# Layer 0 attention of a two-layer block: grouped PV units, and score tiles over the whole TensorE array

## Chip, cores and metric

The kernel runs on one NeuronCore of a Trainium2 chip. The metric is the device time of one execution in microseconds (us). The profile is one execution taken by the hardware profiler; its times are in us from the start of its span.

## What is computed

The reference normalizes x (4 sequences of 1024 tokens, 128 features), runs an attention layer (layer 0) and a routed feed-forward gate beside it, multiplies the two, adds the product to x, and repeats this with a causal attention and a mixture of experts (layer 1). The part that matters here is layer 0's attention. It has 16 query heads and 4 key/value heads of width 64, and its softmax is taken separately over every chunk of 64 keys:

```
scores = einsum('bhqd,bhckd->bhcqk', q, kc) * scale        # c: 16 chunks of 64 keys
w = softmax(scores, axis=-1)
chunk_out = einsum('bhcqk,bhckd->bhcqd', w, vc)
combined = (chunk_out * sum_w).sum(axis=2)
out = combined / (total + 1e-09)
out @ w_o.T
```

A maximum and a sum are therefore needed for each query and each chunk, 16 of each.

## The kernel before, in words

Every engine has a hand-written order, and the engines meet only through semaphores. Layer 0's attention is a loop over **128 slots**. A slot is one head for 512 of the 1024 queries (`SLOTS`, `head_of`); 32 slots make one sequence. Heads 2k and 2k+1 form pair k. All engines walk the same index h, and each works at an offset of a few heads, so one iteration of TensorE's loop (L1223 on) mixes these pieces:

- **Score tiles**, `scores(h, t)` (L1129 to L1139), for head h+2 (t = 1, 2, 3) and head h+3 (t = 0). One tile has 128 queries against all 1024 keys and lands in two PSUM banks (0 and 1). There is only one such buffer: a tile waits on `s_max` until VectorE has read the tile before it. The tile is two matmuls of 512 keys each. L1138 takes rows 0 to 63 of the array, L1139 rows 64 to 127 with a copy of the leading halves of the keys in `far_keys`; both have a contraction of depth 64.
- **Maxima**, `maxima(h, t)` on VectorE (L792): one reduction per score tile. When a head's four tiles are done, TensorE turns the result (`turn_maxima`, L1149, called **tm** below) into PSUM bank 7, and ScalarE copies it out (`max_rows`, L530, four pieces).
- **Turned scores**, `turned_scores(h, u)` (L1161 and L1162, called **ts0 to ts7**), eight units per head, each two full-array matmuls of 512 columns, into PSUM banks 2 and 3 in turn. Unit u waits on `e_ready`, that is on the exponential of unit u-2 (`exps`, ScalarE L539, called exp0 to exp7).
- **Chunk sums**: GpSimd adds the eight exponentials (L409), TensorE reduces them (`sum_chunks`, L1174), VectorE inverts them (`invert`, L800), TensorE spreads the inverses (`spread_inverse`, L1184), and VectorE multiplies the exponentials (`normalize(h, 0..3)`, L806, four a head).
- **PV**, `products(k, u)` (L1196): one unit u of pair k. Its two heads use the two column halves of the array, and the eight units accumulate in PSUM bank 4. `quarter(h, q)` places four single units in a slot: after tm, after the chunk sums, after ts5 and after ts7. ScalarE empties the bank (`output`, L564), and `project_output` (L1213) follows in an odd slot, between ts1 and ts2.
- **Projections into bank 7**: `queries(h)` (L1124) in even slots, and `project_shared(h)` in some odd slots: a half of a key head (L1108) or a value head (L1113), by the table `SHARED`. Per sequence that is 8 key halves and 4 value heads. Both stand before the tile t = 0 of head h+3. ScalarE copies queries out with two copies (`whole_queries`, L509 and L510). A key half is copied by L549, L552 and, for the second half, L551 (the copy into `far_keys`), and VectorE then subtracts (`keys_rest`, L784). tm of the next slot uses bank 7 as well, and `bank_free` makes it wait for these copies.

ScalarE's order in a slot is exp0, `max_rows(h+1)`, exp1, `q_leading(h+3)` (two casts, L519 and L520), exp2 to exp5, `output` in even slots, exp6, `whole_queries` in even slots, `copy_shared`, exp7. VectorE's order is in `for h in range(-11, SLOTS + 6)` (L821): maxima t = 0, normalize(h-2, 2), maxima 1, invert(h-1), normalize(h-2, 3), maxima 2, normalize(h-1, 0), maxima 3, `keys_rest`, normalize(h-1, 1). Between maxima 2 and normalize(h-1, 0) some slots carry an extra operation: slots 13 to 15 of the first three sequences convolve the next one (`convolve`, L768 and L773), and slot 19 of each adds a finished half to x (`add_gated`, L813 and L816; slot 3 of the next sequence carries it too).

TensorE's order around the change is

```
turned_scores(h, 0); turn_maxima(h + 1); quarter(h, 0); scores(h + 2, 1); turned_scores(h, 1)
[odd h: project_output]; turned_scores(h, 2); sum_chunks(h - 1); quarter(h, 1); scores(h + 2, 2)
turned_scores(h, 3); turned_scores(h, 4); spread_inverse(h - 1); scores(h + 2, 3); turned_scores(h, 5)
quarter(h, 2); turned_scores(h, 6); [queries]; [project_shared]; scores(h + 3, 0); turned_scores(h, 7); quarter(h, 3)
```

Of the kernel before, what the change touches and what calls it, by code (L numbers as in the profile page):

```python
# [11 lines left out]
P = 128  # L12
BANK = 512
# [5 lines left out]
def gated_layers(nc, x_in, w_q, w_k, w_v, w_o, w_kgen, b_kgen, w_conv, b_conv,  # L19
# [3 lines left out]
    D = 64  # L23
# [25 lines left out]
    with ctx:  # L49
# [166 lines left out]
        fourth_region = flat2[:, 0:T * BANK].rearrange("p (u q) -> p u q", q=BANK)  # L216
        V = flat2[:, T * BANK:T * BANK + NKV * T * D].rearrange("p (g u d) -> p g u d", g=NKV, d=D)
        outs = flat2[:, 12 * BANK:14 * BANK].rearrange("p (a q) -> p a q", a=2)
        far_keys = flat2[:, 14 * BANK:16 * BANK].bitcast(F16).rearrange("p (g k) -> p g k", g=NKV)
        q_whole = flat2[:, 14 * BANK:16 * BANK].rearrange("p (a q) -> p a q", a=2)  # L220

        hmids = [w.rearrange("p (f t) -> p f t", f=F0 // P) for w in (spare, flat2[:, 0:F0 // P * S])]
# [230 lines left out]
        def _(act):  # L453
# [87 lines left out]
            def copy_shared(h):  # L541

                what, b, g, i = shared_of(h)
                if what == "key":
                    cols = slice(i * BANK, (i + 1) * BANK)
                    act.wait_ge(k_psum, (b * NKV + g) * W1B + i + 1)
                    if b:
                        act.wait_ge(st_psum, ((b - 1) * 2 * NH + NH + 4 * g + 4) * U)
                    nc.scalar.copy(kst[:, g, cols], ps[:, 7, :])  # L549
                    if i:  # L550
                        nc.scalar.copy(far_keys[D:P, g, :], ps[D:P, 7, :])  # L551
                    nc.scalar.copy(kst2[0:D, g, cols], ps[0:D, 7, :]).then_inc(k_hi, 1)  # L552
                else:
                    act.wait_ge(v_psum, b * NKV + g + 1)
                    if b:
                        act.wait_ge(pv_psum, ((b - 1) * NH + NH // 2 + 2 * g + 2) * U)
                    nc.scalar.copy(V[:, g].rearrange("p u d -> p (u d)"), ps[:, 7, :]).then_inc(v_ready, 1)
# [125 lines left out]
        def _(dve):  # L683
# [137 lines left out]
            for h in range(-11, SLOTS + 6):  # L821
# [4 lines left out]
                    normalize(h - 2, 2)  # L826
                if more:
                    maxima(h + 2, 1)
                if late:
                    invert(h - 1)  # L830
                if later:
                    normalize(h - 2, 3)
                if more:
                    maxima(h + 2, 2)
                if h % 2 and pair_left(h) is not None and pair_left(h) % (NH // 2) == NH // 2 - 1:
# [172 lines left out]
        def _(pe):  # L1008
# [119 lines left out]
            def scores(h, t):  # L1128

                b, head, g, half = head_of(h)  # L1130
                i, cols = q_place(h)
                if t == 0:
                    pe.wait_ge(q_hi, h + 1)
                    pe.wait_ge(k_ready, (b * NKV + g + 1) * W1B)
                if h or t:
                    pe.wait_ge(s_max, h * HALF + t)
                tile = slice(cols.start + t * P, cols.start + (t + 1) * P)
                nc.tensor.matmul(ps[:, 0, :], qhi[i][0:D, tile], kst[0:D, g, 0:BANK], start=True, stop=True)  # L1138
                nc.tensor.matmul(ps[:, 1, :], qhi[i][D:P, tile], far_keys[D:P, g, :], start=True, stop=True).then_inc(s_psum, 1)  # L1139

            def turn_maxima(h):

# [41 lines left out]
                    last = nc.tensor.matmul(ps[:, 5, j * P:(j + 1) * P], row_chunks[:, j, :], zinv[:], start=True, stop=True)  # L1184
                last.then_inc(zb_psum, 1)

            def products(k, u):

                b, head, g, half = head_of(2 * k)
                if u == 0:  # L1190
                    pe.wait_ge(v_ready, b * NKV + g + 1)
                    if k:
                        pe.wait_ge(o_ready, k)
                pe.wait_ge(p_ready, (2 * k + 1) * 4 + u // 2 + 1)
                for m in range(2):
                    last = nc.tensor.matmul(ps[m * D:(m + 1) * D, 4, :], V[:, g, u, :], weights_of(2 * k + m)[:, u, :],  # L1196
                                            start=(u == 0), stop=(u == U - 1))
                last.then_inc(pv_psum, 1)

            def quarter(h, q):  # L1200

                k, u = (h // 2 - 2, 5 + q) if h % 2 == 0 and q < 3 else (h // 2 - 1, 0 if h % 2 == 0 else 1 + q)
                if 0 <= k < SLOTS // 2:
                    products(k, u)

            def project_output(k):

# [15 lines left out]
            for h in range(-11, SLOTS + 6):  # L1223
# [2 lines left out]
                    turned_scores(h, 0)  # L1226
                if 0 <= h + 1 < SLOTS:
                    turn_maxima(h + 1)
                quarter(h, 0)
                if more:  # L1230
                    scores(h + 2, 1)
                if here:
                    turned_scores(h, 1)
                if h % 2 and pair_left(h) is not None:
                    project_output(pair_left(h))
                if here:
                    turned_scores(h, 2)
                if late:
                    sum_chunks(h - 1)
                quarter(h, 1)  # L1240
                if more:
                    scores(h + 2, 2)
                if here:
                    turned_scores(h, 3)
                    turned_scores(h, 4)
                if late:
                    spread_inverse(h - 1)
                if more:
                    scores(h + 2, 3)
                if here:  # L1250
                    turned_scores(h, 5)
                quarter(h, 2)
                if here:
                    turned_scores(h, 6)
                if pair_asked(h) is not None:
                    queries(h)
                if shared_of(h) is not None:
                    project_shared(h)
                if 0 <= h + 3 < SLOTS:
                    scores(h + 3, 0)  # L1260
                if here:
                    turned_scores(h, 7)
                quarter(h, 3)


            norm_pe(1)
# [240 lines left out]
```

## Time and profile before

| what | value |
|---|---|
| median of 3 runs | 3059.29 us (3054.16 to 3062.78) |
| the profiled execution's own time | 3056.32 us |
| its span | 3054.5 us |
| mean granted TensorE clock | 0.962 of full speed |
| TensorE matmul busy | 2800.0 us, 92% of the span |
| VectorE busy | 2228.9 us, 73% |
| ScalarE busy | 1801.6 us, 59% |
| GpSimd busy | 1339.6 us, 44% |

Slots 0 to 127 take the stretch from about 170 to 1800 us of the span; layer 1 and its feed-forward gate follow. A row of the timeline gives start, duration, engine, line, operation, operands, the part of the array (rows*columns) and the shape; a bracket at its end gives the idle time of the engine before it and what ended it. Matmuls overlap in a pipeline, so what one costs is read from the start of one to the start of the next, not from its duration. `PE` is TensorE's matmuls, `PEld` its weight loads.

### The profile page before, as it was taken

The page shows a single profiled execution, that of the slowest core. Times are in us where ns is not written, and L with a number is a line of the kernel's source. Part 1 is how long each engine was busy: PE and PEld are TensorE (multiplying, and loading weights), DVE is VectorE, ACT ScalarE, POOL GpSimd, SP SyncE. Part 2 cuts the span into 40 slices and gives each one's busy share as a digit, 9 for nine tenths or more (in the row PEclk, how much of TensorE's full clock was granted, in tenths as well). Part 3 has the DMA queues.
Part 4 walks back from the last instruction along what each step waited for, and adds up shares of the span by engine and source line. Part 5 has one row for each costly group of instructions (what it writes and reads, how often), then busy time and mean ns, then how long its engine had stood idle before and what let it go on. Part 6 is the DMA issues. An engine that isn't in the chain of part 4 may idle for free.

```text
span 3054.5 us, 52922 instructions
## 1 busy us (share of the span) xinstructions
PE 2800.0 (92%) x17488; PEld 1433.7 (47%) x17488; DVE 2228.9 (73%) x3234; ACT 1801.6 (59%) x3510; POOL 1339.6 (44%) x1186
## 2 busy tenths in 40 slices
PE   5879999999999999999999976999979989899898
PEld 3523333333333333333333334777747746667567
DVE  5068887888878888878888865888857557466475
ACT  4356566666566665666666634888855445445454
POOL 1067787777877777877778850000010000000000
PEclk9889999999999999999999985999989999999899
DMA  3000000000000000000000001000000000000000
GB/s 87 1 1 1 1 1 1 1 1 1 1 1 1 1 1 1 1 1 1 1 1 1 1 8 55 1 0 0 0 1 1 1 7 0 7 0 0 7 0 7
DMA packets 25276, 15.42 MB, mean 5 GB/s; under 512 B 7821, under 2 KB 23201, under 8 KB 25121
## 3 DMA queue, kind: packets, MB, share of 16 engines
q1 hardware_dynamic: 25120, 13.43, 1.7%
q8 instruction: 88, 1.44, 0.2%
q14 instruction: 68, 0.55, 0.1%
HBM read 11.33 MB, written 2.10 MB: 4 GB/s over the span
## 4 chain that ended last, share of the span: by engine, by line
PE 77%; DVE 15%; issue 5%; ACT 2%; POOL 0%; DVEq 0%; POOLq 0%; ACTq 0%
PE ps L1196 13%; PE ps L1161 8%; PE ps L1426 7%; PE ps L1162 6%; PE ps L1138 4%; PE ps L1184 4%; DVE big L806 4%; PE ps L1358 3%; DVE negm L792 3%; DVE negm L957 2%; PE ps L1367 2%; PE ps L1213 2%; PE ps L1320 2%; PE ps L1322 2%; PE ps L1321 2%
## 5 line engine op out<-in xcount | busy, mean ns | idle before, releaser
L409 POOL TENSOR_TENSOR att_t<-att_t,big 128x512 f32<-128x512 f32 x768 | 983.7, 1281 | 132.2 <-ACT big L539 62.5
L539 ACT ACTIVATE big<-ps 128x512 f32<-128x512 f32 x1024 | 596.6, 596 | 529.8 <-PE ps L1162 523.1
L792 DVE TENSOR_REDUCE negm<-ps 128x16 f32<-128x1024 f32 x512 | 623.2, 1217 | 141.5 <-PE ps L1139 135.1
L806 DVE TENSOR_TENSOR big<-big,ps 128x1024 f32<-128x1024 f32 x512 | 613.7, 1200 | 27.8 <-PE ps L1184 27.0
L1196 PE MATMUL ps<-big 128*64 128x512 f32 x2048 | 556.3, 623 | 0.7 <-ACT big L564 0.7
L1161 PE MATMUL ps<-qhi,kst 128*128 128x512 f16 x1024 | 398.5, 389 | 0.1
L1162 PE MATMUL ps<-q,kst 128*128 128x512 f16 x1024 | 390.6, 381 | 0.0
L654 ACT ACTIVATE big<-ps 128x512 f32<-128x512 f32 (+3 forms) x384 | 168.1, 489 | 250.9 <-PE ps L1397 188.6
L1426 PEld LDWEIGHTS ps<-vbd,big 128*128 128x128 f32 x2304 | 285.3, 193 | 41.6 <-issue 29.0
L436 POOL COPY wq_dup<-wt 128x64 f32 (+1 forms) x32 | 7.6, 236 | 676.8 <-PE ps L1358 676.7
L1426 PE MATMUL ps<-vbd,big 128*128 (+1 forms) x2304 | 295.9, 275 | 0.0
L1161 PEld LDWEIGHTS ps<-qhi,kst 128*128 128x128 f16 x1024 | 98.8, 96 | 359.4 <-issue 219.6
L409 POOL TENSOR_TENSOR att_t<-big 128x512 f32<-128x512 f32 x128 | 165.2, 1291 | 218.9 <-ACT big L539 218.1
L1138 PE MATMUL ps<-kst,qhi 64*128 64x512 f16 x512 | 200.9, 392 | 57.8 <-DVE negm L792 56.0
L957 DVE TENSOR_REDUCE negm<-ps 128x1 f32<-128x128 f32 (+7 forms) x256 | 191.8, 749 | 45.5 <-PE ps L1370 42.9
L1138 PEld LDWEIGHTS ps<-kst,qhi 64*128 64x128 f16 x512 | 47.4, 93 | 362.2 <-issue 265.2
L1139 PE MATMUL ps<-big,qhi 64*128 64x512 f16 x512 | 201.3, 393 | 0.0
L397 POOL TENSOR_TENSOR q<-big,qhi 64x512 f16<-64x512 f32 x128 | 147.2, 1150 | 111.1 <-ACT qhi L520 111.1
L427 POOL MEMSET kst<- 64x2048 f16 x1 | 2.3, 2283 | 423.1 <-DVE big L917 423.1
L1196 PEld LDWEIGHTS ps<-big 128*64 128x64 f32 x2048 | 102.6, 135 | 172.3 <-issue 169.1
L800 DVE RECIPROCAL zinv<-ps 128x128 f32<-128x128 f32 x128 | 122.2, 955 | 79.8 <-PE ps L1174 75.2
L1320 PE MATMUL ps<-vbd,big 128*128 128x128 f16 x1024 | 178.1, 219 | 1.2 <-DVE big L901 1.1
(211 smaller groups left out, 5077.6 us busy)
## 6 DMA issues: line engine op xcount, KB each, us to landing
x_sb<-in_L_attn_hidden_states SPq DMA_DIRECT2D x4, 512.0 KB, 6.2
big<-in_L_ffn_W SPq DMA_DIRECT2D x8, 256.0 KB
big<-in_L_ffn_w SPq DMA_DIRECT2D x1, 2048.0 KB, 8.3
out_x<-x_sb SPq DMA_DIRECT2D x4, 512.0 KB, 3.2
big<-in_L_attn_Wqkv SPq DMA_DIRECT2D x1, 768.0 KB, 7.6
big<-in_L_attn_w_q SPq DMA_DIRECT2D x1, 512.0 KB, 7.3
big<-in_L_attn_w_o SPq DMA_DIRECT2D x1, 512.0 KB, 5.4
vcur<-in_positions SPq DMA_DIRECT2D x2, 256.0 KB, 3.9
```

The source lines that it names most:

```text
L409: last = nc.gpsimd.tensor_tensor(w, e[:, 0] if u == 1 else w, e[:, u], ALU.add)
L539: nc.scalar.activation(weights_of(h)[:, u, :], ps[:, 2 + u % 2, :], ACT.Exp).then_inc(e_ready, 1)
L792: nc.vector.tensor_reduce(negm[h % 2][:, t, 0:16], s_ps.rearrange("p (u c r) -> p c u r", u=U, c=NCH), mybir.AxisListType.XY, ALU.max, neg ...
L806: nc.vector.tensor_tensor(e, e, ps[:, 5, :].unsqueeze(1).to_broadcast([P, 2, BANK]), ALU.mult).then_inc(p_ready, 1)
L957: nc.vector.tensor_reduce(negm1[:, t % HALF, :], s_ps[:, 0:(t + 1) * P], AX, ALU.max, negate=True).then_inc(s1_max, 1)
L1138: nc.tensor.matmul(ps[:, 0, :], qhi[i][0:D, tile], kst[0:D, g, 0:BANK], start=True, stop=True)
L1139: nc.tensor.matmul(ps[:, 1, :], qhi[i][D:P, tile], far_keys[D:P, g, :], start=True, stop=True).then_inc(s_psum, 1)
L1161: nc.tensor.matmul(dst, kst[:, g, u * P:(u + 1) * P], qhi[i][:, cols], start=True, stop=False)
L1162: nc.tensor.matmul(dst, kst2[:, g, u * P:(u + 1) * P], q2[i][:, cols], start=False, stop=True).then_inc(st_psum, 1)
L1196: last = nc.tensor.matmul(ps[m * D:(m + 1) * D, 4, :], V[:, g, u, :], weights_of(2 * k + m)[:, u, :], start=(u == 0), stop=(u == U - 1))
L1320: nc.tensor.matmul(dst, hi, w_hi, start=(f == 0), stop=False)
L1426: last = nc.tensor.matmul(ps[:, 4 + t % 2, 0:D + 1], big1[:, half, blk, bass.ds(t % HALF * P, P)], v1[:, bass.ds(h, 1), blk, :].rearrange( ...
```

## The change

Score tiles use the whole array: both matmuls of a tile take all 128 rows (`qhi`, whose upper 64 rows repeat the lower ones, against `kst`, whose lower 64 rows hold the leading halves of the keys and whose upper 64 rows hold their remainders). `far_keys` and its copy go. The PV units of a pair are taken two at a time: a slot has two groups of two units, one behind score tile 1 and one behind score tile 3. In an odd slot units 0 to 3 of pair (h-3)/2 run, in the even slot after it units 4 to 7. `project_output` moves to between ts3 and ts4, score tile 3 moves behind ts5, and the tile t = 0 of head h+3 moves ahead of `queries` and `project_shared`. On VectorE, normalize(h-2, 3) moves ahead of invert(h-1).

```diff
@@ layout @@
-        far_keys = flat2[:, 14 * BANK:16 * BANK].bitcast(F16).rearrange("p (g k) -> p g k", g=NKV)
@@ ScalarE, copy_shared @@
-                    if i:
-                        nc.scalar.copy(far_keys[D:P, g, :], ps[D:P, 7, :])
@@ VectorE loop @@
+                if later:
+                    normalize(h - 2, 3)
                 if late:
                     invert(h - 1)
-                if later:
-                    normalize(h - 2, 3)
@@ TensorE, scores @@
-                tile = slice(cols.start + t * P, cols.start + (t + 1) * P)
-                nc.tensor.matmul(ps[:, 0, :], qhi[i][0:D, tile], kst[0:D, g, 0:BANK], start=True, stop=True)
-                nc.tensor.matmul(ps[:, 1, :], qhi[i][D:P, tile], far_keys[D:P, g, :], start=True, stop=True).then_inc(s_psum, 1)
+                for c in range(W1B):
+                    last = nc.tensor.matmul(ps[:, c, :], qhi[i][:, cols.start + t * P:cols.start + (t + 1) * P],
+                                            kst[:, g, c * BANK:(c + 1) * BANK], start=True, stop=True)
+                last.then_inc(s_psum, 1)
@@ TensorE, products @@
-            def products(k, u):
+            def products(h, i):
+                k, first = (h - 3) // 2 if h % 2 else (h - 4) // 2, (0 if h % 2 else 4) + 2 * i
+                if not 0 <= k < SLOTS // 2:
+                    return
...
+                for u in range(first, first + 2):
...
-            def quarter(h, q):
-
-                k, u = (h // 2 - 2, 5 + q) if h % 2 == 0 and q < 3 else (h // 2 - 1, 0 if h % 2 == 0 else 1 + q)
-                if 0 <= k < SLOTS // 2:
-                    products(k, u)
@@ TensorE loop @@
-                quarter(h, 0)
                 if more:
                     scores(h + 2, 1)
+                products(h, 0)
                 if here:
                     turned_scores(h, 1)
-                if h % 2 and pair_left(h) is not None:
-                    project_output(pair_left(h))
-                if here:
                     turned_scores(h, 2)
                 if late:
                     sum_chunks(h - 1)
-                quarter(h, 1)
                 if more:
                     scores(h + 2, 2)
                 if here:
                     turned_scores(h, 3)
+                if h % 2 and pair_left(h) is not None:
+                    project_output(pair_left(h))
+                if here:
                     turned_scores(h, 4)
                 if late:
                     spread_inverse(h - 1)
+                if here:
+                    turned_scores(h, 5)
                 if more:
                     scores(h + 2, 3)
-                if here:
-                    turned_scores(h, 5)
-                quarter(h, 2)
+                products(h, 1)
                 if here:
                     turned_scores(h, 6)
+                if 0 <= h + 3 < SLOTS:
+                    scores(h + 3, 0)
                 if pair_asked(h) is not None:
                     queries(h)
                 if shared_of(h) is not None:
                     project_shared(h)
-                if 0 <= h + 3 < SLOTS:
-                    scores(h + 3, 0)
                 if here:
                     turned_scores(h, 7)
-                quarter(h, 3)
```

## Rows read from the trace of the kernel before

**Rows 1.** The page: the chain that ended last, by engine.
```profile
PE 77%; DVE 15%; issue 5%; ACT 2%; POOL 0%; DVEq 0%; POOLq 0%; ACTq 0%
```

**Rows 2.** Waits of TensorE's matmuls, slots 1 to 124: us, times, longest.
```profile
PE ps L1138 <- DVE negm L792: 48.5, 41, 2.1
```

**Rows 3.** Stretches, tm to tm: length; busy us of PE, PEld, DVE, ACT, POOL; clock.
```profile
980.46:1006.12 25.66, 24.64 (x127) 8.72 (x126) 20.95 (x20) 16.38 (x33) 20.30 (x17) 1.00 0.00 1
1006.12:1032.50 26.38, 24.84 (x128) 8.72 (x126) 20.96 (x20) 17.06 (x34) 19.98 (x17) 1.00 0.00 1
1032.50:1057.90 25.40, 25.40 (x141) 10.29 (x140) 21.94 (x21) 16.01 (x32) 19.94 (x17) 1.00 0.00 1
1709.02:1732.89 23.87, 23.74 (x125) 8.37 (x124) 20.35 (x19) 15.42 (x31) 19.98 (x17) 1.00 0.01 1
748.42:850.97 102.55, 95.03 (x497) 33.50 (x496) 89.75 (x78) 61.67 (x124) 82.94 (x66) 1.00 0.00 1
```

**Rows 4.** Timeline of TensorE's matmuls, beginning of an even slot.
```profile
1046.08 0.27 PE L1149 MATMUL ps<-ident,negm 128*128 128x128 f32 x1
1046.28 1.08 PE L1196 MATMUL ps<-big 128*64 128x512 f32 x4
1047.29 0.39 PE L1138 MATMUL ps<-kst,qhi 64*128 64x512 f16 x1
...
1047.62 0.39 PE L1161 MATMUL ps<-qhi,kst 128*128 128x512 f16 x1
...
1048.06 0.38 PE L1161 MATMUL ps<-qhi,kst 128*128 128x512 f16 x1
...
1048.58 0.43 PE L1174 MATMUL ps<-att_t,chunk_rows 128*32 128x128 f32 x8
1048.94 1.08 PE L1196 MATMUL ps<-big 128*64 128x512 f32 x4
```

**Rows 5.** Timeline of TensorE at the loop's end: two PV units back to back.
```profile
1798.24 1.94 PE L1196 MATMUL ps<-big 128*64 128x512 f32 x8
```

**Rows 6.** Timeline around a key half, all engines.
```profile
989.90 1.02 PE L1108 MATMUL ps<-vcur,wk_dup 128*128 128x512 f32 x2
...
992.05 0.69 DVE L784 TENSOR_TENSOR kst<-ps,kst 64x512 f16<-64x512 f32 x1 [2.00 <-ACT kst L552]
...
993.91 1.22 DVE L792 TENSOR_REDUCE negm<-ps 128x16 f32<-128x1024 f32 x1
...
995.19 0.39 PE L1138 MATMUL ps<-kst,qhi 64*128 64x512 f16 x1 [0.74 <-DVE negm L792]
```

**Rows 7.** Timeline of the same slot: from ts1 to the weight load of ts4.
```profile
995.51 0.39 PE L1161 MATMUL ps<-qhi,kst 128*128 128x512 f16 x1
...
996.15 0.60 ACT L539 ACTIVATE big<-ps 128x512 f32<-128x512 f32 x1 [1.06 <-PE ps L1162]
...
997.26 0.62 ACT L520 CAST qhi<-big 64x512 f16<-64x512 f32 x1
...
997.90 0.60 ACT L539 ACTIVATE big<-ps 128x512 f32<-128x512 f32 x1
...
998.55 0.10 PEld L1161 LDWEIGHTS ps<-qhi,kst 128*128 128x128 f16 x1 [0.28 <-ACT big L539]
```

**Rows 8.** Timeline: a projection of queries, the second copy out of it, the next tile.
```profile
1002.86 1.02 PE L1124 MATMUL ps<-hcur,wt 128*128 128x512 f32 x2
...
1003.81 0.39 PE L1138 MATMUL ps<-kst,qhi 64*128 64x512 f16 x1
...
1004.52 0.59 ACT L510 ACTIVATE big<-ps 64x512 f32<-64x512 f32 x1
```

**Rows 9.** Timeline of TensorE: a long wait in a convolving slot, and what follows.
```profile
1185.93 0.58 PE L1138 MATMUL ps<-kst,qhi 64*128 64x512 f16 x1 [2.13 <-DVE negm L792]
...
1189.34 0.39 PE L1161 MATMUL ps<-qhi,kst 128*128 128x512 f16 x1
```

**Rows 10.** A stretch of 3 us right behind that wait, columns as in the stretches above.
```profile
1186.00:1189.00 3.00, 3.00 (x8) 0.46 (x7) 3.00 (x3) 0.60 (x1) 2.10 (x3) 0.50 0.00 0
```

More of the change, by code:

```diff
@@ L1185, in spread_inverse @@
                 last.then_inc(zb_psum, 1)
-            def products(k, u):
+            def products(h, i):
+                k, first = (h - 3) // 2 if h % 2 else (h - 4) // 2, (0 if h % 2 else 4) + 2 * i
+                if not 0 <= k < SLOTS // 2:
+                    return
                 b, head, g, half = head_of(2 * k)
[L1190 to L1198, printed above, removed]
-            def quarter(h, q):
-                k, u = (h // 2 - 2, 5 + q) if h % 2 == 0 and q < 3 else (h // 2 - 1, 0 if h % 2 == 0 else 1 + q)
-                if 0 <= k < SLOTS // 2:
-                    products(k, u)
+                for u in range(first, first + 2):
+                    if u == 0:
+                        pe.wait_ge(v_ready, b * NKV + g + 1)
+                        if k:
+                            pe.wait_ge(o_ready, k)
+                    pe.wait_ge(p_ready, (2 * k + 1) * 4 + u // 2 + 1)
+                    for m in range(2):
+                        last = nc.tensor.matmul(ps[m * D:(m + 1) * D, 4, :], V[:, g, u, :], weights_of(2 * k + m)[:, u, :],
+                                                start=(u == 0), stop=(u == U - 1))
+                    last.then_inc(pv_psum, 1)
             def project_output(k):
```

## Prediction

> **What bounds the kernel now.** I read the chain that ended last first: TensorE holds 77% of it, VectorE 15% [rows 1]. Layer 0's attention is over half of the span, so I cut that loop from tm to tm. In a pair of slots with a value head TensorE shows no idle time; in a plain pair it lacks 0.13 us of 23.87, in the two kinds of key pair 1.0 and 1.5 us [rows 3]. The loop is thus a TensorE stream with short waits; the largest group is score tiles that wait for VectorE's maxima, 48.5 us in 41 waits [rows 2]. What counts is therefore how long TensorE's stream becomes, and which wait the new order opens. An engine with slack (VectorE 20 us in a pair, ScalarE 15, GpSimd 20 [rows 3]) can still set a wait, because all orders are fixed.
>
> **TensorE's stream.** *PV.* A single unit takes 1.01 us to the next instruction [rows 4]. Two units back to back last 1.94 instead of 1.08 us [rows 5], so a second unit in a group adds 0.86 and a group takes 1.87. Each change between whole and split array adds about 0.09 ahead of the split part: ts2 to the chunk sums takes 0.52, ts0's two matmuls 0.44 (1047.62 to 1048.06) [rows 4]. Four units with three entries of their own (the fourth comes from the chunk sums, split already) cost 4 x 1.01 + 3 x 0.09 = 4.31; two groups with two entries cost 2 x 1.87 + 2 x 0.09 = 3.92. Saved: 0.4 us a slot.
>
> *Scores.* A half-depth tile takes 0.33 us to ts1 [rows 4], and two of the four in a slot are entered from a whole-array instruction, 0.09 each: 4 x 0.33 + 0.18 = 1.5. A full-depth tile is two matmuls like a turned score's: 0.43, in all 1.73, with no change of the array to either side. Added: about 0.25. Weight loads stay under matmuls, as for turned scores.
>
> The stream gets 0.15 us shorter a slot, 0.3 a pair; over 63 pairs that is only 19 us. The rows show no chunk sums followed by a whole-array tile; I take the 0.36 of the change into PV [rows 4], with 0.1 either way as bounds.
>
> *A rule against this.* That a tile's price hardly moves follows from the rows: 0.33 us for the half-depth pair, of which 0.1 is the change of the array. The Trainium skill (TensorEngine Tiling (Array Packing), Performance Considerations) advises row tiling for a contraction of at most 64, which this change gives up. By that rule alone each tile would pay for a second matmul. It is a rival below, worked out from rows.
>
> **The waits of the new order.** I lay each engine's order out by hand from rows. A tile's second matmul now starts 0.22 later; ts1 to exp1 takes 0.64 [rows 7] and is the same pattern, so a reduction can start 0.65 after its tile. It takes 1.22, and the next tile follows 0.06 behind its end [rows 6]: tile to tile at least 1.92.
>
> 1. *tm behind queries (every odd slot).* Queries take 0.95 with the change of the array behind them, 0.86 without; their second copy ends 2.25 after their start (1002.86 to 1005.11) [rows 8]. Before, tile 0, ts7, a PV unit and ts0 stood between them and tm. Now it is ts7 and ts0: tm is due 0.86 + 0.43 + 0.43 = 1.72 after queries and may go at 2.3. **0.6 us.**
> 2. *Tile 1 behind tile 0 (even slots).* Between them stand ts7, ts0 and tm (0.11), no PV unit any more: due after 0.43 x 3 + 0.11 = 1.41, allowed after 1.92. **0.5 us** in plain pairs. A value projection covers it. In odd slots wait 1 does.
> 3. *ts4 behind exp2 (even slots).* ts4 waits for exp2, which stands on ScalarE behind exp1 and both casts of `q_leading`. From ts1 to ts4's weight load this takes 3.04, and before it just fitted: TensorE had a PV unit in between and ended up 0.28 late on the load only [rows 7]. Now ts1, ts2, chunk sums, tile 2 and ts3 give 0.44 + 0.52 + 0.36 + 0.44 + 0.43 = 2.19. **0.85 us.** In odd slots `project_output` (0.89 by eight matmuls of 0.11) now stands there and covers it.
> 4. *Tile 1 behind a key half.* VectorE's order puts `keys_rest` and a normalize ahead of the next reduction. From the key projection's start to `keys_rest` takes 2.15, to the reduction 4.02, to the next tile 1 5.29 [rows 6]. Before, tile 0, ts7, two PV units, ts0 and tm lay in between. Now it is only 0.86 + 0.43 + 0.43 + 0.11 = 1.83. **3.45 us**, wait 2 included. Both key halves cost this; without the copy into `far_keys` the second half loses the extra 0.7 us that rows 3 show (26.38 against 25.66).
>
> The swap of normalize and invert costs nothing: invert waits for the chunk sums, which now come over 3 us behind tile 1, and normalize fits in between; if that cover fell away it would be at most one normalize, 1.1 us. Dropping the `far_keys` copies is in item 4. No transfer is touched.
>
> **The sum.** The table `SHARED` leaves 27 key pairs, 15 value pairs and 20 without, among slots 1 to 124. Plain pair: 23.7 - 0.3 + 0.6 + 0.5 + 0.85 = 25.35, that is +1.5, x 20 = 30 us. Value pair: 25.4 - 0.3 + 0.6 + 0.85, +1.15, x 15 = 17. Key pair: stream 24.6 - 0.3 + 0.6 + 0.85 + 3.45 = 29.2 against a mean of 26.0, +3.2, x 27 = 86. Something comes back: the eight slots with `convolve` and `add_gated` took 102.55 [rows 3], 7 us over four plain pairs, because VectorE was late for tile 0. Tile 0 now lies behind a whole PV group, and most of that delay is hidden: -6 in each of three sequences, -18.
>
> *The clock.* A wait of 2.13 us in one convolving slot ended with the granted clock at 0.50, that is 1.2 GHz [rows 9, 10]; a tile, a turned score and a PV unit then took 3.41 us (1185.93 to 1189.34), where the same three take 0.33 + 0.44 + 0.09 + 1.01 = 1.87 [rows 4]: 1.54 lost. The stretch of rows 3 with waits of that kind kept 1.00, so such a wait does it sometimes. The new ones are half as long again, broken only by tm: I take nine in ten of 27 and 1.5 us each, +37; bounds 0 and 42. The Trainium skill (TensorE: Matmul & The Clock Gate, HAM oscillation) says that waits between bursts throttle the array again each time. By that rule the clock falls 27 times, 42 us.
>
> Total: 30 + 17 + 86 - 18 + 37 = +152. The profiled execution's 3056.3 (3 us under the median shown) becomes **3208 us**, 5% slower.
>
> **Rivals.**
> - *The waits, but the clock holds* (tm in the middle is enough): 3208 - 37 = **3171**. For it: rows 3's eight slots at 1.00. Against it: rows 9, 10.
> - *TensorE stays the bound, faster.* If the copies, casts and reductions keep ahead, only the stream moves: 3056 - 19 = **3037**; if the 48 us of old waits went too, 2989. It decides at wait 3: exp2 must come within 2.19 us of ts1. Rows 7 speak against it: exp1, two casts and exp2 are a chain of their own that already touched ts4.
> - *The tiles pay in full.* If changes of the array cost nothing where split parts meet, or a full-depth tile can't hide its loads, the row tiling's loss counts whole: 0.22 x 512 = 113, a quarter of it hidden because tile 1 waits anyway: 3208 + 85 = **3293**. Rows 4 and 5 speak against it.
> - *Half of it.* The engines settle in another phase and the four waits (0.6 x 62 + 0.5 x 20 + 0.85 x 62 + 3.45 x 27 = 193 us) shrink by half; the clock then holds: 3208 - 97 - 37 = **3074**. Each wait was laid out from a chain seen in the rows, which speaks against it.
>
> A measurement of this kernel can tell 0.3% (9 us) from no change.
>
> **How the numbers follow.** Forecast 0.57 (own range 3170 to 3250), clock holds 0.2, half of it 0.09, TensorE bound and faster 0.08, tiles in full 0.06. The waits were taken to 0.1 us, over 62 pairs and four waits some 25 us either way. The range 3072 to 3280 takes in the first three with these bounds and leaves out the faster rival and the full price, 0.14 together. Of the half case a small part would end within 0.3%. Faster 0.08, same 0.02, slower 0.90.
>
> **What would show it.** Right: tm idle about 0.6 us in odd slots, put down to L510; ts4's load waiting for exp2 in even slots only; L784 or the reduction behind it ending waits of 3 us after each key half; plain pairs of 25.3 us; a falling clock in key pairs; PV in groups of eight instructions and 1.94 us. Wrong: no idle TensorE around ts4, or pairs under 23.9 us, would mean that the chains overlap better than I laid them out; a score tile over 0.55 us to its neighbour would mean that I mispriced it.

## The result, and the profile after

The changed kernel takes **3180.8 us** (median of 4 runs, 3177.1 to 3183.9) against 3058.5 for the kernel before: a ratio of 1.0399, interval 1.0381 to 1.0418, or 122 us more. Its profiled execution took 3183.9 us, 127.6 more than the profiled one before.

Where the time came from is seen by cutting layer 0's loop from tm to tm as in [rows 3], for every pair of slots. From slot 1 to slot 125 the loop grew from 1588.7 to 1707.9 us, by 119; the start took 7 us more and what lies behind the loop 1 us. By kind of pair:

| pairs, slots 1 to 124 | number | before, us | after, us | difference | forecast |
|---|---|---|---|---|---|
| with a key half | 27 | 704.5 | 810.6 | +106 | +123 (86 + 37 for the clock) |
| with a value half | 15 | 380.1 | 396.3 | +16 | +17 |
| without a projection | 20 | 504.0 | 501.0 | -3 | +12 (30 - 18) |

The page of the changed kernel, the chain that ended last by engine and the granted clock in 40 slices:

```profile
PEclk9889999999999999999999997799999989989899
...
PE 78%; DVE 11%; issue 5%; ACT 5%; POOL 1%; DVEq 0%; ACTq 0%; POOLq 0%
```

VectorE fell from 15 to 11% of the chain and ScalarE rose from 2 to 5 [rows 1]. The waits of TensorE's matmuls in the same slots say why (us, times, longest):

```profile
PE ps L1135 <- DVE negm L789: 62.8, 49, 2.0
PE ps L1159 <- ACT big L538: 41.3, 62, 0.7
PE ps L1147 <- ACT big L509: 36.9, 62, 0.7
PE ps L1147 <- DVE kst L781: 29.9, 27, 1.1
```

The first row answers to [rows 2]. The other three are ts4 behind the exponentials, tm behind the copies of the queries, and tm behind `keys_rest`. In the kernel before the same view gives nothing for the first of these three, 0.2 us for the second and 4.7 us for the third. All of this view's rows add up to 64 us before and 172 after. They count idle time from the end of the matmul before, and those ends are modelled; read from start to start, less what the matmul before takes when nothing waits, the same waits come to some 72 and 205 us.

Stretches of the changed kernel (length; busy us of PE, PEld, DVE, ACT, POOL; clock): a key pair at full clock, a key pair in which the clock fell, a value pair, a plain pair, the eight slots that convolve; then, inside the second, the stretch with its two waits and the stretch right behind them:

```profile
1047.30:1076.22 28.92, 24.52 (x127) 10.18 (x128) 21.05 (x20) 16.16 (x34) 19.97 (x17) 1.00 0.00 1
1133.17:1163.75 30.58, 26.16 (x127) 10.45 (x128) 21.05 (x20) 16.17 (x34) 20.00 (x17) 0.94 0.00 1
1106.75:1133.17 26.42, 25.12 (x140) 11.63 (x141) 21.70 (x21) 15.66 (x33) 20.45 (x17) 1.00 0.00 1
1832.10:1857.11 25.01, 23.54 (x125) 9.73 (x124) 20.35 (x19) 15.22 (x32) 20.00 (x17) 1.00 0.01 1
797.83:898.59 100.76, 94.42 (x496) 38.84 (x497) 87.40 (x78) 60.77 (x125) 83.79 (x66) 1.00 0.00 1
1143.00:1150.00 7.00, 3.89 (x17) 1.47 (x17) 4.00 (x4) 3.70 (x9) 4.62 (x4) 1.00 0.00 0
1150.20:1153.40 3.20, 3.20 (x10) 0.70 (x7) 2.24 (x2) 0.00 (x0) 0.00 (x0) 0.50 0.00 0
```

TensorE's busy time in a plain pair is 23.54 us, 0.2 under [rows 3]: the stream did get slightly shorter, and the pair grew all the same, by 1.14 us. A key pair idles 4.4 us, and in 20 of the 27 TensorE then runs at 0.50 of its clock for a while, which makes the pair 1.66 us longer. The loop has 21 such slow stretches and the loop before has 5; the 21st stands in the first pair of the loop, 25.33 us long, where the kernel before has one too.

The timeline of the changed kernel, all engines, around a key half, and then a plain pair at the loop's end:

```profile
1145.97 0.69 DVE L781 TENSOR_TENSOR kst<-ps,kst 64x512 f16<-64x512 f32 x1 [3.30 <-ACT kst L549]
1146.70 1.22 DVE L803 TENSOR_TENSOR big<-big,ps 128x1024 f32<-128x1024 f32 x1
1146.82 0.30 PE L1147 MATMUL ps<-ident,negm 128*128 128x128 f32 x1 [1.11 <-DVE kst L781]
1147.84 1.22 DVE L789 TENSOR_REDUCE negm<-ps 128x16 f32<-128x1024 f32 x1
1149.11 0.60 PE L1135 MATMUL ps<-kst,qhi 128*128 128x512 f16 x2 [2.00 <-DVE negm L789]
...
1833.18 1.94 PE L1198 MATMUL ps<-big 128*64 128x512 f32 x8
1835.05 0.39 PE L1159 MATMUL ps<-qhi,kst 128*128 128x512 f16 x1
...
1837.44 1.09 ACT L538 ACTIVATE big<-ps 128x512 f32<-128x512 f32 x2
1838.09 0.39 PE L1159 MATMUL ps<-qhi,kst 128*128 128x512 f16 x1 [0.68 <-ACT big L538]
1838.54 1.05 PE L1182 MATMUL ps<-zinv,row_chunks 128*128 128x128 f32 x8
1839.43 0.38 PE L1159 MATMUL ps<-qhi,kst 128*128 128x512 f16 x1
...
1843.13 1.02 PE L1121 MATMUL ps<-hcur_odd,wt 128*128 128x512 f32 x2
1844.79 0.59 ACT L509 ACTIVATE big<-ps 64x512 f32<-64x512 f32 x1
1845.53 0.30 PE L1147 MATMUL ps<-ident,negm 128*128 128x128 f32 x1 [0.51 <-ACT big L509]
...
1855.74 0.59 PE L1135 MATMUL ps<-kst,qhi 128*128 128x512 f16 x2
1856.38 1.22 DVE L789 TENSOR_REDUCE negm<-ps 128x16 f32<-128x1024 f32 x1 [0.22 <-PE ps L1135]
1857.66 0.61 PE L1135 MATMUL ps<-kst,qhi 128*128 128x512 f16 x2 [0.27 <-DVE negm L789]
```

All four waits of the forecast stand here. ts4 starts 3.04 us behind ts1 (1835.05 to 1838.09); tile 1 starts 1.92 behind tile 0 (1855.74 to 1857.66); tm starts 2.40 behind the queries (1843.13 to 1845.53). Behind a key half VectorE does `keys_rest`, a normalize and only then the reduction that tile 1 waits for, and TensorE idles twice, 1.11 and 2.00 us, with one tm in between. By starts these waits are longer than their brackets say: 0.67 us ahead of tm, 0.43 ahead of tile 1 and 0.84 ahead of ts4 in this plain pair, and 3.46 in a key pair's two together. A group of two PV units takes 1.87 us (1833.18 to 1835.05).

### The profile page after: what moved, and what is told of

The parts are those of the page before. It is cut to its first block, busy times and chain, and to the rows that moved or that the text cites. A ratio compares the mean times of both kernels' runs of the same rounds, so it can differ in the third digit from the quotient of the medians.

```text
span 3182.1 us, 52906 instructions
## 1 busy us (share of the span) xinstructions
PE 2818.0 (89%) x17488; PEld 1525.8 (48%) x17488; DVE 2224.0 (70%) x3234; ACT 1776.6 (56%) x3494; POOL 1343.7 (42%) x1186
## 3 DMA queue, kind: packets, MB, share of 16 engines
q1 hardware_dynamic: 25120, 13.43, 1.6%
## 4 chain that ended last, share of the span: by engine, by line
PE 78%; DVE 11%; issue 5%; ACT 5%; POOL 1%; DVEq 0%; ACTq 0%; POOLq 0%
PE ps L1198 15%; PE ps L1135 7%; PE ps L1420 7%; PE ps L1159 6%; PE ps L1160 5%; PE ps L1352 3%; PE ps L1182 3%; DVE negm L789 3%; DVE negm L954 2%; PE ps L1361 2%; PE ps L1121 2%; PE ps L1314 2%; PE ps L1316 2%; PE ps L1315 2%; PE ps L1386 2%
## 5 line engine op out<-in xcount | busy, mean ns | idle before, releaser
L538 ACT ACTIVATE big<-ps 128x512 f32<-128x512 f32 x1024 | 584.1, 596 | 541.7 <-PE ps L1160 536.9
L1198 PE MATMUL ps<-big 128*64 128x512 f32 x2048 | 524.4, 635 | 0.7 <-issue 0.7
L1135 PE MATMUL ps<-kst,qhi 128*128 128x512 f16 x1024 | 314.0, 389 | 75.8 <-DVE negm L789 73.0
L1198 PEld LDWEIGHTS ps<-big 128*64 128x64 f32 x2048 | 129.2, 141 | 269.8 <-issue 232.8
L396 POOL TENSOR_TENSOR q<-big,qhi 64x512 f16<-64x512 f32 x128 | 158.2, 1236 | 112.8 <-ACT qhi L519 112.8
L1314 PE MATMUL ps<-vbd,big 128*128 128x128 f16 x1024 | 178.1, 219 | 1.2 <-DVE big L898 1.1
L1316 PE MATMUL ps<-vbd,big 128*128 128x128 f16 x1024 | 178.0, 219 | 0.0
L898 DVE TENSOR_TENSOR big<-big 128x1024 f16<-128x1024 f32 x128 | 155.7, 1216 | 30.3 <-ACT big L618 30.3
```

What stands on the lines that cost most here:

```text
L538: nc.scalar.activation(weights_of(h)[:, u, :], ps[:, 2 + u % 2, :], ACT.Exp).then_inc(e_ready, 1)
L1135: last = nc.tensor.matmul(ps[:, c, :], qhi[i][:, cols.start + t * P:cols.start + (t + 1) * P], kst[:, g, c * BANK:(c + 1) * BANK], start=T ...
L1314: nc.tensor.matmul(dst, hi, w_hi, start=(f == 0), stop=False)
L1316: last = nc.tensor.matmul(dst, lo, w_hi, start=False, stop=(f == F1 // P - 1))
```

## The experiments

Ratios are to the kernel before, timed on the same chip; 1% is 30.5 us. The kernel after has 1.0399. The table cuts each profiled execution's loop as above (us; the last column counts the stretches granted at 0.50 in it); a profiled execution stands up to 9 us beside its kernel's median, and a difference of two loops up to 14 us beside that of the ratios.

| kernel | ratio | 27 key pairs | 15 value pairs | 20 plain pairs | slow stretches |
|---|---|---|---|---|---|
| before | 1 | 704.5 | 380.1 | 504.0 | 5 |
| after | 1.0399 | 810.6 | 396.3 | 501.0 | 21 |
| after, queries ahead of tile 0 | 1.0321 | 781.8 | 399.2 | 496.3 | 15 |
| after, exp2 ahead of the casts | 1.0318 | 795.5 | 388.0 | 493.2 | 20 |
| after, normalize ahead of the keys | 1.0242 | 751.9 | 396.3 | 501.1 | 4 |
| after, half-depth tiles | 1.0357 | 809.7 | 391.8 | 490.7 | 22 |
| after, swap undone | 1.0667 | 825.0 | 408.1 | 542.7 | 30 |
| before, full-depth tiles | 1.0044 | 700.8 | 386.1 | 510.6 | 3 |
| before, PV groups | 1.0299 | 751.2 | 403.9 | 515.5 | 2 |
| before, PV groups and swap | 1.0080 | 721.1 | 385.1 | 507.1 | 6 |
| before, normalize ahead of the keys | 0.9916 | 676.7 | 380.1 | 502.6 | 4 |
| after, the first three edits | 0.9992 | 706.0 | 386.2 | 487.2 | 1 |
| the same, half-depth tiles | 0.9884 | 707.2 | 374.0 | 467.5 | 8 |

**Queries ahead of tile 0.** In TensorE's slot; this undoes one piece of the change:
```
+                if pair_asked(h) is not None:
+                    queries(h)
+                if shared_of(h) is not None:
+                    project_shared(h)
                 if 0 <= h + 3 < SLOTS:
                     scores(h + 3, 0)
-                if pair_asked(h) is not None:
-                    queries(h)
-                if shared_of(h) is not None:
-                    project_shared(h)
```


> The changed kernel (3181 us) with queries and the shared projections put back ahead of tile 0 of head h+3. Theory of the four waits: tm is then due 0.43 us later behind queries, so wait 1 nearly closes, but tile 1 now comes only 1.41 us behind tile 0 in odd slots too, against 1.92 allowed, and that wait takes its place: a gain of 0.1 us in each of 62 pairs, 0.43 us in each of 27 key pairs, and a loss of 0.5 us in each of 15 value pairs whose projection no longer lies between the tiles. Sum -11 us, about 3170. Rival (wait 1 simply shrinks by the 0.43 in every pair, nothing takes over): -27 us, 3154.

Measured: 1.0321 (1.0307 to 1.0335), 24 us less than after. TensorE's waits:

```profile
PE ps L1135 <- DVE negm L789: 67.6, 67, 2.0
...
PE ps L1147 <- ACT big L509: 8.9, 45, 0.4
```

tm's wait fell from 36.9 to 8.9 us, and tile 1 took over in slots where it had not waited before (67 waits instead of 49), as the theory had it: by the table the plain pairs became 0.24 us shorter each and the value pairs 0.19 longer. But the key pairs lost 29 us together, a third of it in slow stretches (6 fewer by 1.66). So the theory's mechanism is there, and the sum came near the rival's 27 by another way.

**exp2 ahead of the casts.** On ScalarE:
```
-                    exps(h, range(1, 2))
+                    exps(h, range(1, 3))
                 if 0 <= h + 3 < SLOTS:
                     q_leading(h + 3)
                 if here:
-                    exps(h, range(2, 6))
+                    exps(h, range(3, 6))
```


> The changed kernel with one edit on ScalarE: exp2 ahead of the two casts of q_leading instead of behind them. Theory: wait 3 (ts4 behind exp2 in even slots, 0.85 us in 62 of them) goes, -53 us, about 3128, and no idle time of TensorE ahead of ts4 is left. Rival (TensorE only meets the next late thing, exp3 or the spread of the inverses): a gain under 25 us, above 3156, with idle time moved to ts5 or to the spread.

Measured: 1.0318 (1.0303 to 1.0334), 25 us less; the theory had 53, the rival under 25. The wait itself is gone (41.3 us in 62 waits without the edit, one wait with it), and an even plain slot went from 13.43 to 12.58 us, the 0.85 forecast. What came back is seen by slot. First an odd slot with `add_gated`, then the even slot of a key pair in which the clock fell, and the wait inside the first:

```profile
861.65:874.89 13.24, 11.67 (x66) 5.28 (x66) 11.71 (x11) 6.85 (x15) 12.06 (x10) 1.00 0.00 0
...
719.75:736.91 17.16, 14.54 (x59) 5.04 (x60) 13.54 (x12) 7.66 (x17) 8.87 (x8) 0.80 0.00 0
...
873.60 0.59 PE L1135 MATMUL ps<-kst,qhi 128*128 128x512 f16 x2 [1.57 <-DVE negm L789]
```

The first had 11.59 us without the edit. TensorE now reaches tile 0 of the next head (the tile behind ts6) before VectorE, which is held up by `add_gated`, has read tile 3, and waits 1.57 us there; the odd slots of three value pairs grew by 1.72. The second had 16.93: in seven key pairs the clock stayed at 0.50 twice as long as before, and the edit gained nothing there, while 13 others with a slow stretch gained their 0.85. So ts4's wait had covered later ones, and the forecast, which put a price on each, had them as a sum. The rival's way (TensorE meets the next late thing) is thus seen too, but the idle time went to the score tiles, 62.8 to 76.9 us in the loop, and not to ts5 or the spread.

**The normalize ahead of the keys.** On VectorE:
```
+                if late:
+                    normalize(h - 1, 1)
                 if shared_of(h) is not None:
                     keys_rest(h)
-                if late:
-                    normalize(h - 1, 1)
```


> The changed kernel with one edit on VectorE: normalize(h-1, 1) ahead of keys_rest, so that it runs while the key copies are still on their way. Theory: in a key pair tile 1 comes 4.15 instead of 5.29 us behind the key projection, 1.14 us in each of 27 pairs, -31 us; the pause falls to 2.3 us, of the kind that dropped the clock only sometimes, so of the 20 clock falls in key pairs about half go, -16 us: about 3134, between 3117 (no fall left) and 3150 (all stay). Rival (the wait is ScalarE's copies or bank 7, and VectorE's order has no part in it): no change, 3181.

Measured: 1.0242 (1.0226 to 1.0259), 48 us less, for the theory's 47. A key pair, and tile 1's waits:

```profile
667.60:695.39 27.79, 24.52 (x126) 10.18 (x127) 21.14 (x20) 16.16 (x34) 19.96 (x17) 1.00 0.00 1
```
```profile
PE ps L1135 <- DVE negm L789: 32.6, 50, 1.2
```

Each key pair lost 1.13 us (28.92 to 27.79), which is the normalize that stood in the way; x 27 = 31. The longest wait for a reduction fell from 2.0 to 1.2 us, and with it the slow stretches from 21 to 4, 17 x 1.66 = 28. By the table the key pairs lost just that, 59 us in the profiled execution, and the other pairs nothing. That the median agrees with the theory to 1 us is in part luck: the theory had half of the falls go, 16 us, and in the profiled execution 17 of 20 went.

**Half-depth tiles back.** The changed kernel with the tiles and the `far_keys` copies of the kernel before:
```
-                for c in range(W1B):
-                    last = nc.tensor.matmul(ps[:, c, :], qhi[i][:, ...], kst[:, g, ...], ...)
-                last.then_inc(s_psum, 1)
+                nc.tensor.matmul(ps[:, 0, :], qhi[i][0:D, tile], kst[0:D, g, 0:BANK], start=True, stop=True)
+                nc.tensor.matmul(ps[:, 1, :], qhi[i][D:P, tile], far_keys[D:P, g, :], start=True, stop=True).then_inc(s_psum, 1)
```


> The changed kernel with the score tiles alone undone: two half-depth matmuls side by side, far_keys and its copy back. Theory: a tile costs the stream the same, as the split of the array costs 0.1 on each side; its end comes 0.22 us earlier, which takes 0.2 us off wait 2 (20 pairs) and wait 4 (27 pairs), -10 us; the copy into far_keys gives 0.6 us back in 13 key pairs, +8: about 3179, within 10 us. Rival (the full-depth tile pays for its second matmul, the row tiling's loss counts): about 85 us less, 3096.

**Full-depth tiles alone.** The kernel before with the tiles of the change, nothing else (the same edit the other way round).

> The kernel before with the score tiles alone changed: both matmuls over the whole array, far_keys and its copy gone, all orders as before. Here TensorE is the bound. Theory: four tiles take 1.73 instead of 1.5 us a slot, +0.2 us in each of 127 slots, +26 us; the ends 0.22 us later cost 0.2 us in 27 key pairs and the dropped copy gives some 0.5 us back in 13: about +24 us, 3078. Rival (the tile rule: the second matmul is paid in full): 512 x 0.22 = +113 us, 3167.

Measured: 1.0357 (1.0341 to 1.0373) for the first, 13 us less than after, and 1.0044 (1.0031 to 1.0057) for the second, 13 us more than before. In the kernel before each plain slot without convolving grew by 0.20 us with full-depth tiles (11.82 and 12.05 to 12.02 and 12.25); key pairs with a first half grew by 0.28 (25.67 to 25.95), those with a second half, which lost the `far_keys` copy, became 0.42 shorter (26.37 to 25.95). The theories had 2 us less and 24 more. The two runs agree, and the rival in which a tile pays for its second matmul in full (+85 here, +113 alone) falls: of the 0.22 us a tile that a second matmul takes, a half-depth pair gives about 0.1 back behind it (0.32 to the next instruction, for the 0.22 of a single matmul) and 0.09 ahead of it where it follows a whole-array instruction.

**The swap on VectorE undone.** The changed kernel with `invert` ahead of the normalize again:
```
-                if later:
-                    normalize(h - 2, 3)
                 if late:
                     invert(h - 1)
+                if later:
+                    normalize(h - 2, 3)
```


> The changed kernel with VectorE's swap undone: invert(h-1) ahead of normalize(h-2, 3) again. The prediction priced the swap at nothing. The changed kernel's spread of the inverses now goes through TensorE 0.19 us faster a slot than before the change (entry 0.22 instead of 0.33, eight matmuls in 0.89 instead of 0.96). Theory A: that comes from the swap, since the spread also waits for normalize(h-2, 3), which is then done long ahead; undoing it costs 0.1 to 0.2 us in each of 125 slots, +12 to +25 us, up to 3205. Theory B: it comes from the new neighbours of the spread on TensorE, and the swap is worth nothing: within 6 us of the changed kernel.

Measured: 1.0667 (1.0649 to 1.0686), **82 us more** than after; both expectations were far too small. The eight slots that convolve, a plain pair, and VectorE's timeline in an odd plain slot, followed by the inverse in an even slot of the changed kernel:

```profile
822.42:935.36 112.94, 99.47 (x496) 39.16 (x497) 92.30 (x78) 60.90 (x125) 82.83 (x66) 0.97 0.00 1
1887.01:1912.45 25.44, 23.97 (x125) 9.57 (x126) 20.36 (x19) 15.24 (x32) 19.96 (x17) 1.00 0.00 1
```
```profile
1916.44 0.96 DVE L797 RECIPROCAL zinv<-ps 128x128 f32<-128x128 f32 x1 [2.00 <-PE ps L1172]
1917.31 1.16 DVE L803 TENSOR_TENSOR big<-big,ps 128x1024 f32<-128x1024 f32 x1
1918.39 1.21 DVE L789 TENSOR_REDUCE negm<-ps 128x16 f32<-128x1024 f32 x1
...
1836.51 0.96 DVE L797 RECIPROCAL zinv<-ps 128x128 f32<-128x128 f32 x1 [0.54 <-PE ps L1172]
```

Without the swap VectorE stands idle for 2.00 us (1.66 in an even slot) until the chunk sums are there, and then has the inverse, a normalize and a reduction to do at once. With the swap the normalize fills most of that hole: in an even slot 0.54 us are left. In a plain pair this shows as 0.43 us. In the eight convolving slots, where VectorE has more to do, it costs 12 (112.94 against 100.76). In the loop of the profiled execution the loss is 68 us, 42 of it in the plain pairs, and three things make it up: the waits of score tiles grew by 29 (92.2 against 62.8), the spread takes some 0.2 us more a slot (0.97 to its next matmul and 0.35 ahead of it, against 0.89 and 0.22), which is 26, and nine more slow stretches are 15. What the swap is worth in the kernel before, without the rest of the change, was not run.

**The PV groups alone.** The kernel before with its PV units in two groups, at the places of quarters 0 and 2:
```
-                quarter(h, 0)
+                products(h, 0)
...
-                quarter(h, 1)
...
-                quarter(h, 2)
+                products(h, 1)
...
-                quarter(h, 3)
```


> The kernel before with PV alone changed: two groups of two units, at the first and the third of the four old places (behind tm and behind ts5), all else as before. Theory: the stream gets 0.4 us a slot shorter, -51 us; but no PV unit stands between ts1 and ts4 any more, so wait 3 opens in 62 even slots, +53 us, and tm may wait 0.2 us behind queries, +12 us: about 3068, from 3050 to 3085. Rival (grouping saves nothing, a pair costs two single units): +53 + 12, about 3119. Rival (no wait opens): 3003.

Measured: 1.0299 (1.0283 to 1.0314), 91 us more than before, where no expectation came near it. TensorE's waits:

```profile
PE ps L1184 <- DVE big L806: 62.6, 88, 1.0
PE ps L1161 <- ACT big L539: 30.9, 62, 0.7
PE ps L1138 <- DVE negm L792: 29.2, 41, 2.0
PE ps L1149 <- DVE kst L784: 28.2, 27, 1.4
PE ps L1149 <- ACT big L510: 8.1, 42, 0.2
```

Two of the lower four are the theory's: ts4 behind the exponentials (30.9 us for 53) and tm behind the queries (8.1 for 12). The tiles' wait was there before (48.5), and tm's behind `keys_rest`, 28.2 for 4.7 before, was not in the theory. The first, 62.6 us, was not either: the spread waits for the last normalize of the head before, which sits behind the inverse on VectorE. Before, a PV unit stood between the chunk sums and the spread and hid it (7.9 us in 27 waits).

**The PV groups and the swap.** The last kernel with the normalize ahead of the inverse too, to see whether that wait was the swap's to remove.

> The kernel before with PV in groups behind tm and behind ts5 (as in e7_groups_alone, 91 us slower) and VectorE's swap as well: normalize(h-2, 3) ahead of invert(h-1). In the groups alone TensorE's spread waited 63 us in 88 slots for that normalize. Theory: with the swap normalize runs while the chunk sums are still to come, the spread's wait goes, and what is left is the stream's gain against wait 3: 62 us less than the groups alone, about 3080. Rival (the swap only trades one wait for another, as invert then ends as late as normalize did): within 20 us of the groups alone, 3122 to 3160.

Measured: 1.008 (1.0063 to 1.0097), 24 us more than before, and 67 less than without the swap, for the theory's 62. The first row of the last kernel is replaced by one of 7.3 us:

```profile
PE ps L1138 <- DVE negm L792: 41.3, 42, 2.4
PE ps L1161 <- ACT big L539: 29.0, 58, 0.7
PE ps L1184 <- DVE zinv L800: 7.3, 26, 0.3
```

So in both orders, this one and the changed kernel's, the swap is worth 67 to 82 us once PV stands in groups. And between this kernel (24 us slower than before) and the changed one (122) lie only the full-depth tiles, 13 us, and the moved pieces. So some 85 us come with the moves, if these parts add up: tile 1 now stands ahead of a PV group, `project_output` and tile 3 come later, tile 0 stands ahead of the queries. Only the last was undone alone (24 us, above); the others were not run singly.

**The normalize ahead of the keys, in the kernel before.** Only the VectorE edit of the third experiment, without the change.

> The kernel before with normalize(h-1, 1) ahead of keys_rest on VectorE, the edit that took 48 us off the changed kernel. Theory: tile 1 may come 4.15 us behind a key half, and the old order brings it at 4.5 by itself, so the wait of 0.8 to 1.1 us in 27 key pairs goes: -22 to -30 us, about 3028, and no clock fall is involved. Rival (those waits come from bank 7 or from ScalarE's copies): no change.

Measured: 0.9916 (0.9903 to 0.993), 26 us less than before, inside the theory's range. The wait behind key halves was there already; the change made it longer.

**All three edits.** The changed kernel with queries ahead of tile 0, exp2 ahead of the casts and the normalize ahead of the keys.

> The changed kernel with three edits together: queries and shared projections ahead of tile 0, exp2 ahead of the casts, normalize(h-1, 1) ahead of keys_rest. Alone they took 24, 25 and 48 us off it (by their ratios). Theory: exp2's edit had lost half of its 53 us because clock falls in key pairs grew longer; with the pauses of the key pairs cut, the falls go and it gives its 53: 3176 - 48 - 53 - 12 = 3063, level with before. Rival (gains are not additive the other way, the waits are one and the same time): no better than 3110.

Measured: 0.9992 (0.9979 to 1.0005), level with the kernel before and 124 us less than after. Alone the three took off 24, 25 and 48 us, in sum 97; the loops of the profiled executions lost 31, 31 and 59, in sum 121, and together 128. So they add up or a little better, and by how much the runs don't settle. After the first slots no slow stretch is left. One of the three, the queries' place, takes back a piece of the change; the other two change orders that it had left alone.

**All three edits with half-depth tiles.**

> The three edits together on the changed kernel, and half-depth score tiles besides, so that of the change only the PV groups, the moved pieces and the swap are left. Theory: half-depth tiles are worth 0.2 us a slot in the stream and 0.2 us in the waits behind maxima, -13 us on the changed kernel and about -25 where TensorE is nearer to its bound: 3035 to 3045, a little faster than before, since the grouped units shorten the stream by 0.4 us a slot and the convolving slots no longer wait. Rival (waits 1 and 2 are the bound and eat it): as the three edits, 3063.

Measured: 0.9884 (0.9862 to 0.9906), median 3014.4 us, 35 us under the kernel before (the theory had 11 to 21), and so faster than both. Here the half-depth tiles bring 33 us instead of 13: 1.0 us in a plain pair, 0.8 in a value pair, nothing in key pairs, where seven slow stretches come back. A plain pair gains two to three times what it does in the two runs above (0.5 and 0.33 us). By starts the tile ahead of a PV group goes from 0.53 to 0.32 us, as tile and group are both split and share one change of the array; in the kernel before no tile stands ahead of a PV unit. In the changed kernel the wait of ts4 took 0.1 us of the gain back (0.69 to 0.79 us idle); here that wait is gone.

## Why the prediction came out as it did

The time (3180.8 for 3208) lies in the forecast's own range, and the account behind it, a stream that hardly changes and four waits, is what the trace shows. The profiled execution took 24 us less than the 3208: the key pairs came out 17 below their forecast, the plain pairs 15 and the value pairs 1, while 8 us outside the loop were not in it. So the terms were 33 us too high in sum, and the time stood nearer by the 8, which is luck. By steps:

- **The stream.** Forecast 0.15 us shorter a slot, -19 over the loop. A group takes the 1.87 that was worked out, and full-depth tiles cost 0.20 a slot (full-depth tiles alone), for 0.25. The stream shrank by more than that: by starts, a plain pair without its waits went from 23.67 us (23.87 less 0.20) to 23.07 (25.01 less 0.67, 0.84 and 0.43), 0.6 where 0.3 was forecast. The loop's balance says the same: some 133 us more of waits and 16 more slow stretches (some 26) make +159, and it grew by 119, so the stream gave back some 40. What the forecast did not have is the spread, 0.19 us cheaper a slot, 0.38 a pair. The swap made it so: undone, the spread takes 0.2 more.
- **Waits 1 to 3.** Measured 2.40, 1.92 and 3.04 us from producer to consumer, for 2.3, 1.92 and 3.04. The waits are 0.67, 0.43 and 0.84 in the plain pair shown, by starts, for 0.6, 0.5 and 0.85; in a key pair tm waits a little longer behind the queries, 0.78. The pair took 25.01 for 25.35, and the spread is the difference.
- **Wait 4.** From the key projection to tile 1 it takes 5.29 us again (1057.94 to 1063.23 in the pair at full clock), and TensorE waits 3.46 of them by starts, for 3.45. Key pairs at full clock took 28.92 for 29.2, both halves alike. That its cause is the normalize behind `keys_rest` was shown by moving it: 1.13 us a pair, in the changed kernel and 26 us in the kernel before.
- **The clock.** Its falls behind these waits were forecast as 24 of 1.5 us; 20 key pairs show one behind them, at 1.66 us (30.58 against 28.92), which is 33 for 37. The rival in which it holds falls. The Trainium skill (TensorE: Matmul & The Clock Gate, HAM oscillation) tells of a kernel whose array is throttled again at every wait between its bursts of matmuls; here 6 of the 26 key pairs behind the first kept 1.00 throughout, and when the wait behind a key half was cut by 1.13 us, all but 3 did. So a wait of this kind makes a fall likely and no more, and shortening it paid twice in the changed kernel. In the kernel before the same edit took 26 us off for 1.0 us in each of 27 key pairs, and no fall was involved.
- **The swap priced at nothing: this step missed.** The forecast laid the new order out with the swap in it, so the total did not suffer. But it said that the edit costs nothing and that without it at most 1.1 us a slot was at stake in one place, and gave the eased convolving slots (-18 us) to the PV group ahead of tile 0. With that group in place and the swap undone the eight slots take 112.94 us, 11 more than four plain pairs of 25.44. So the swap is what eases them, and whether the PV group has a part in it no run shows. It brought more than the 18: the plain pairs, convolving ones among them, ended 3 us lower instead of 12 higher.
- **The tiles in full.** The rival's 85 us fell with two runs of 13 each. The Trainium skill (TensorEngine Tiling (Array Packing), Performance Considerations) advises row tiling for a contraction of 64. The runs agree in direction, and the size is a ninth of what the second matmul alone would give (13 of 113).
- **Faster, TensorE the bound.** Refuted in the changed kernel: 172 us of waits. The kernel with three edits, level with before, shows where they come from: two orders on ScalarE and VectorE that were left as they were, and the change's own move of tile 0 ahead of the queries. With the swap the grouping alone cost 24 us, and most of the rest came with the moves. What the grouping gains is small: the kernel before with one of these edits runs at 0.9916, the best grouped one at 0.9884, some 10 us apart with intervals that meet, where the stream alone was to give 0.4 us a slot (some 50). The other two edits were not run on the kernel before; the waits that they remove come to 0.2 us there, so by this estimate they would bring it nothing.
- **Half of it.** The waits did not shrink in another phase: by starts the four rows of TensorE's waits add up to some 203 us, for 193 laid out (171 by their idle brackets).

## What to carry to other kernels

When a piece of work is moved in an engine's fixed order, lay out what stood between each producer and its consumer and subtract the piece: all four chains came out of rows of the old trace to 0.1 us, and so did the waits, read from start to start (to 0.2 for tm behind the queries in key pairs). The one that was missed in an experiment (the spread behind the normalize) was the one pair that had not been laid out. A change of order on an engine that is not the bound is priced by the hole that it fills: here a swap of two instructions on VectorE was worth 67 to 82 us. And a regrouping that loses should be taken apart: the grouping with the swap cost 24 of the 122 us, and with three edits to the orders and the old tiles it ran 1.2% faster than the kernel that it started from. Most of that, 0.8%, one of the edits gives to the old kernel by itself.

## What was not expected of the hardware

A wait and the clock's fall behind it are one price: 1.13 us less of waiting in a key pair took 17 of 20 slow stretches with it, so that each us of wait removed there was worth nearly two in the profiled execution (59 us for 31) and one and a half by the medians (48). In the kernel before, where key pairs had next to no falls, the same edit was worth its own size (26 for 27). And what two half-depth matmuls save against full-depth ones depends on what stands around them: 0.05 us a tile in the kernel before, 0.12 in an order with few waits (1.0 us over the eight tiles of a plain pair), where the rows of single tiles differ by 0.10 (0.33 and 0.43).
